# A 96-row GNN, mixer and int8 layer on one core: the mixer's out-projection is placed earlier, the low halves of the split weights go to VectorE alone, and three row additions become accumulating DMAs

### What is the reference?

```python
def _L0_gnn_ref(x, ...):
    q = x @ wq.T + bq
    k = x @ wk.T + bk
    v = x @ wv.T + bv
    q2 = (q @ wiq.T + biq).reshape(N, H, D).transpose(1, 0, 2)
    k2 = (k @ wik.T + bik).reshape(N, H, D).transpose(1, 0, 2)
    v2 = (v @ wiv.T + biv).reshape(N, H, D).transpose(1, 0, 2)
    ...
    scores = jnp.einsum('hnd,hmd->hnm', q2, k2) * scale + mask[None]
    attn = jax.nn.softmax(scores, axis=-1)
    out = jnp.einsum('hnm,hmd->hnd', attn, v2)
    return out.transpose(1, 0, 2).reshape(N, OUT_F) @ wo.T + bo

def _L0_mix_ref(src, ...):
    # linear attention: y = (qf . kv) / (qf . sum(kf)), then the out-projection
    attn_out = _linear_attention(_layer_norm(src, g1, be1), qkv_w, qkv_b, out_w, out_b)
    x = src + attn_out
    h = jax.nn.gelu(_layer_norm(x, g2, be2) @ w1 + b1, approximate=False)
    return x + h @ w2 + b2

xn = _layernorm(x, axis=-1)
x = x + _L0_gnn_ref(xn, ...) + _L0_mix_ref(xn[None], ...)[0]
# _L0_ffn_ref rounds its input by rows and rhs by columns to int8 (scale = absmax / 127)
x = x + _L0_ffn_ref(_layernorm(x, axis=-1)[None], L0_ffn_rhs)[0]
```

### What does the change do?

The out-projection of the mixer (ow) moves from behind v to between q2 and k2, with the second layer norm, its transposes and affine step behind it. All 40 low parts are made on VectorE. The additions of out_b, bo, b2 and of the mixer's rows `y1_rows` become DMAs that accumulate into their target. The scaling of quarters 1 and 3 of `rhs` moves later, the high and low parts of v are made by halves, and the small products of the edge codes move by a few chunks.

```diff
--- before.py
+++ after.py
...
@@ -53,7 +53,7 @@
 DIGIT0 = 80
 
 
-ORDER = ["q", "mk", "mq", "mv", "k", "q2", "k2", "v", "ow", "v2", "w12", "wo"]
+ORDER = ["q", "mk", "mq", "mv", "k", "q2", "ow", "k2", "v", "v2", "w12", "wo"]
...
-POOL_UNITS = (1, 3, 5, 7, 8, 10, 12, 14, 16, 17, 18, 22, 24, 27, 30, 33)
...
-        bo_rows, b2_rows = (rhs_stage[0:N, 0, i * D:(i + 1) * D] for i in range(2))
-        outb_rows = rhs_stage[0:N, 1, 0:D]
-        base_rows, ln2_rows, ln2T = x_rows, bo_rows, lnT
+        base_rows, ln2_rows, ln2T = x_rows, xn_rows, yT
...
-            def low_weights(u0, u1):
-
-                for u in range(u0, u1):
-                    if u in POOL_UNITS:
-                        pool.wait_ge(ev("w_high"), u + 1)
-                        pool.tensor_tensor(w_lo[:, u % PART_BUFS, :], unit(u), w_hi[:, u % PART_BUFS, :], ALU.subtract)\
-                            .then_inc(ev("w_low_pool"), 1)
-
...
-            low_weights(0, UNIT0["ow"])
+
+            pool.wait_ge(ev("ln_done"), 2)
+            pool.wait_ge(ev("xn_tr"), 2)
+            pool.dma_start(xn_rows[:, :], row_vectors[4], accum_op=ALU.add).then_inc(ev("xn_outb"), 16)
+            pool.dma_start(base_rows[:, :], row_vectors[2], accum_op=ALU.add).then_inc(ev("base"), 16)
             pool.wait_ge(ev("edge_ps"), 1)
             pool.dma_start(rhs_stage[:, 0, :], rhs[0]).then_inc(ev("rhs_full0"), 16)
             pool.wait_ge(ev("kf_rows"), 2)
             pool.dma_start(rhs_stage[:, 1, :], rhs[1]).then_inc(ev("rhs_full1"), 16)
-
-            for c in range(4):
+            pool.wait_ge(ev("base"), 16)
+            pool.dma_start(base_rows[:, :], row_vectors[3], accum_op=ALU.add).then_inc(ev("base"), 16)
+
+            for c in range(2):
                 pool.wait_ge(ev("rhs_pmax"), c + 1)
                 pool.partition_all_reduce(ramax[:, c % 2, :], ramax[:, c % 2, :], P,
...
-                if c == 1:
...
-                        pool.wait_ge(ev("rhs_rounded"), i + 1)
-                        pool.dma_start(rhs_stage[:, i, :], rhs[2 + i]).then_inc(ev(f"rhs_full{i}"), 16)
-
-            pool.wait_ge(ev("y_high"), 1)
-            pool.tensor_tensor(y_parts[:, :, 1, 0:N], yT[:, :, :], y_parts[:, :, 0, 0:N], ALU.subtract)\
-                .then_inc(ev("y_low"), 1)
-
-            u0, u1, u2 = (UNIT0[w] for w in ("ow", "v2", "wo"))
-            pool.wait_ge(ev("rhs_rounded"), 4)
-            for i, dst in enumerate((bo_rows, b2_rows, outb_rows)):
-                pool.dma_start(dst, row_vectors[2 + i]).then_inc(ev("row_vectors_loaded"), 16)
-            low_weights(u0, u0 + 4)
-            pool.wait_ge(ev("row_vectors_loaded"), 48)
-            pool.wait_ge(ev("ln_done"), 2)
-            pool.tensor_tensor(xn_rows[:, :], xn_rows[:, :], outb_rows, ALU.add).then_inc(ev("xn_outb"), 1)
-            pool.wait_ge(ev("v_high"), 1)
-            pool.tensor_tensor(v_parts[:, :, 1, 0:N], vT[:, :, :], v_parts[:, :, 0, 0:N], ALU.subtract)\
-                .then_inc(ev("v_low"), 1)
-            low_weights(u0 + 4, u1 + 4)
-            pool.tensor_tensor(base_rows[:, :], x_rows[:, :], bo_rows, ALU.add).then_inc(ev("base"), 1)
-            low_weights(u1 + 4, u1 + 7)
-            pool.wait_ge(ev("base"), 1)
-            pool.tensor_tensor(base_rows[:, :], base_rows[:, :], b2_rows, ALU.add).then_inc(ev("base"), 1)
-            low_weights(u1 + 7, u2 + 2)
-            pool.wait_ge(ev("base"), 2)
+            for i in range(2):
+                pool.wait_ge(ev("rhs_rounded"), i + 1)
+                pool.dma_start(rhs_stage[:, i, :], rhs[2 + i]).then_inc(ev(f"rhs_full{i}"), 16)
+
             pool.wait_ge(ev("y1_rows"), 2)
-            pool.tensor_tensor(base_rows[:, :], base_rows[:, :], y1_rows[:, :], ALU.add).then_inc(ev("base"), 1)
+            pool.wait_ge(ev("base"), 32)
+            pool.dma_start(base_rows[:, :], y1_rows[:, :], accum_op=ALU.add).then_inc(ev("base"), 16)
+            for c in range(2, 4):
+                pool.wait_ge(ev("rhs_pmax"), c + 1)
+                pool.partition_all_reduce(ramax[:, c % 2, :], ramax[:, c % 2, :], P,
+                                          bass.bass_isa.ReduceOp.max).then_inc(ev("rhs_amax"), 1)
 
...
             round_rhs(0)
-            round_rhs(1)
-            drain_T("q2", (0, 1), q2T, "biq", "q2T")
+            act.wait_ge(ev("chunk_done"), chunk_count("q2", 1))
+            add_bias((0, 1), 0, q2T, "biq", "q2T")
             act.wait_ge(ev("yT"), 2)
             A.activation(y_parts[:, :, 0, 0:N], yT[:, :, :], ACT.Copy).then_inc(ev("y_high"), 1)
+            high_weights(16, 20)
+            act.wait_ge(ev("chunk_done"), chunk_count("q2", 3))
+            add_bias((0, 1), 1, q2T, "biq", "q2T")
+            high_weights(20, 24)
+            round_rhs(1)
+            deviation(2)
             act.wait_ge(ev("chunk_done"), chunk_count("k2", 1))
-            add_bias((2, 3), 0, k2T, "bik", "k2T")
+            add_bias((0, 1), 0, k2T, "bik", "k2T")
+            act.wait_ge(ev("chunk_done"), chunk_count("k2", 3))
+            add_bias((0, 1), 1, k2T, "bik", "k2T")
             round_rhs(2)
-            act.wait_ge(ev("chunk_done"), chunk_count("k2", 3))
-            add_bias((2, 3), 1, k2T, "bik", "k2T")
-            round_rhs(3)
-            high_weights(16, 18)
             for g in range(4):
                 act.wait_ge(ev("scores_shifted"), g + 1)
                 hs = group_heads(g)
@@ -425,25 +401,23 @@
                 A.activation(pg, pg, ACT.Exp).then_inc(ev("probs_exp"), 1)
                 if g == 1:
                     act.wait_ge(ev("chunk_done"), chunk_count("v", 1))
-                    add_bias((0, 1), 0, vT, "bv", "vT")
-                    high_weights(18, 19)
-                if g == 2:
-                    high_weights(19, 20)
-                if g == 3:
-                    high_weights(20, 21)
-                    A.activation(warm[:, 3:4], eps[:, :], ACT.Sqrt).then_inc(ev("warm"), 1)
+                    add_bias((2, 3), 0, vT, "bv", "vT")
+                    act.wait_ge(ev("vT"), 1)
+                    A.activation(v_parts[:, 0:TPB, 0, 0:N], vT[:, 0:TPB, :], ACT.Copy).then_inc(ev("v_high"), 1)
+            high_weights(24, 28)
             act.wait_ge(ev("chunk_done"), chunk_count("v", 3))
-            add_bias((0, 1), 1, vT, "bv", "vT")
+            add_bias((2, 3), 1, vT, "bv", "vT")
             act.wait_ge(ev("vT"), 2)
-            A.activation(v_parts[:, :, 0, 0:N], vT[:, :, :], ACT.Copy).then_inc(ev("v_high"), 1)
-            high_weights(21, 24)
+            A.activation(v_parts[:, TPB:KT, 0, 0:N], vT[:, TPB:KT, :], ACT.Copy).then_inc(ev("v_high"), 1)
+            high_weights(28, 29)
             for g in (1, 3):
                 hs = group_heads(g)
                 act.wait_ge(ev("probs_tr"), g + 1)
                 A.activation(probsT[:, hs[0]:hs[-1] + 1:2, :], tiles(4 + g)[0:N, :, :], ACT.Copy)\
                     .then_inc(ev("probsT_odd"), 1)
-            high_weights(24, 32)
-            deviation(2)
+                high_weights(29 + g // 2, 30 + g // 2)
+            high_weights(31, 32)
+            round_rhs(3)
             A.activation(warm[:, 1:2], eps[:, :], ACT.Gelu).then_inc(ev("warm"), 1)
...
-                    if u not in POOL_UNITS:
-                        for i, cs in enumerate(unit_cols(u)):
-                            dve.wait_ge(ev("w_high"), u + 1 + i)
-                            V.tensor_tensor(w_lo[:, u % PART_BUFS, cs], unit(u)[:, cs], w_hi[:, u % PART_BUFS, cs],
-                                            ALU.subtract).then_inc(ev("w_low_dve"), 1)
+                    for i, cs in enumerate(unit_cols(u)):
+                        dve.wait_ge(ev("w_high"), u + 1 + i)
+                        V.tensor_tensor(w_lo[:, u % PART_BUFS, cs], unit(u)[:, cs], w_hi[:, u % PART_BUFS, cs],
+                                        ALU.subtract).then_inc(ev("w_low"), 1)
...
             scale_rhs(0)
-            scale_rhs(1)
 
             for h in range(2):
                 js = slice(TPB * h, TPB * (h + 1))
@@ -691,11 +663,21 @@
             for h in range(2):
                 js = slice(TPB * h, TPB * (h + 1))
                 V.tensor_tensor(yT[:, js, :], tiles(4 + h), negT[:, js, :], ALU.mult).then_inc(ev("yT"), 1)
+            dve.wait_ge(ev("y_high"), 1)
+            V.tensor_tensor(y_parts[:, :, 1, 0:N], yT[:, :, :], y_parts[:, :, 0, 0:N], ALU.subtract)\
+                .then_inc(ev("y_low"), 1)
+            low_weights(16, 24)
+            scale_rhs(1)
+            dve.wait_ge(ev("xn_outb"), 16)
+            for h in range(2):
+                cs = slice(h * HALF, (h + 1) * HALF)
+                dve.wait_ge(ev("chunk_done"), chunk_count("ow", 3))
+                V.tensor_tensor(y1_rows[:, cs], bank[2 + h][0:N, :], xn_rows[:, cs], ALU.add).then_inc(ev("y1_rows"), 1)
+            layer_norm(2, y1_rows[:, :], ln2_rows[:, :], "y1_rows", (1, 2))
             max_rhs(2)
+            affine_T((2, 3), ln2T, "g2", "be2", "ln2_tr", "ln2T")
             max_rhs(3)
```

(94 more changed lines are left out.)

### What did one profiled run look like?

How to read it: one execution, slowest core, us unless ns; L and a number is a source line. 1 busy time by engine, 2 the same in 40 slices (tenths; PEclk the granted TensorE clock), 3 DMA queues, 4 the chain that set the end, 5 groups by cost and what they waited for, 6 DMA issues and landing times.

```text
span 209.3 us, 3463 instructions
## 1 busy us (share of the span) xinstructions
PE 185.9 (89%) x1366; PEld 167.4 (80%) x1366; DVE 175.7 (84%) x240; ACT 91.1 (44%) x136; POOL 80.1 (38%) x49
## 2 busy tenths in 40 slices
PE   7899988999994999999999949996987676699994
PEld 7799956899883999999999949995855454689763
DVE  3789899697896739999949996899899999787874
ACT  2395880227801010166411189526994075174000
POOL 3004894008990030202122006990799949000002
PEclk9999999999999999999999995799999999589999
DMA  5999889978799994884999991988678756000002
GB/s 163 415 424 409 271 338 326 371 271 299 238 349 424 423 418 146 282 304 146 398 424 326 315 349 67 274 335 313 229 274 280 266 194 236 28 3 0 0 0 78
DMA packets 8594, 54.45 MB, mean 260 GB/s; under 512 B 1346, under 2 KB 1730, under 8 KB 2306
## 3 DMA queue, kind: packets, MB, share of 16 engines
q1 hardware_dynamic: 7296, 48.02, 62.6%
q0 software_dynamic: 912, 5.37, 6.9%
q10 hardware_dynamic: 372, 0.85, 1.3%
HBM read 53.85 MB, written 0.39 MB: 259 GB/s over the span
## 4 chain that ended last, share of the span: by engine, by line
DVE 43%; PE 26%; DMA 15%; ACT 7%; issue 6%; SPq 1%; ACTq 0%; DVEq 0%
DVE w_lo L509 13%; DMA ring<-weights 10%; PE bank L851 9%; DMA rhs_stage<-rhs 5%; DVE rhs_stage L662 4%; DVE ramax L649 3%; DVE rinv L660 3%; ACT w_hi L363 3%; DVE kvz L725 3%; PE bank L867 3%; PE bank L868 2%; PE bank L869 2%; PE bank L1068 2%; DVE rhs_stage L665 2%; ACT rhs_stage L369 2%
## 5 line engine op out<-in xcount | busy, mean ns | idle before, releaser
L273 POOL TENSOR_TENSOR w_lo<-ring,w_hi 128x1024 fp32r<-128x1024 f32 x16 | 48.8, 3072 | 19.8 <-ACT w_hi L363 19.7
L509 DVE TENSOR_TENSOR w_lo<-ring,w_hi 128x1024 fp32r<-128x1024 f32 (+2 forms) x25 | 47.9, 1948 | 3.4 <-ACT w_hi L363 3.4
L851 PE MATMUL bank<-xnT,ring 128*128 128x96 f32 x384 | 47.3, 287 | 0.4 <-DMA ring<-weights 0.4
L851 PEld LDWEIGHTS bank<-xnT,ring 128*128 128x128 f32 x384 | 46.5, 203 | 1.2 <-issue 0.6
L363 ACT ACTIVATE w_hi<-ring 128x1024 fp32r<-128x1024 f32 (+2 forms) x41 | 40.5, 1030 | 8.1 <-DMA ring<-weights 4.7
L867 PE MATMUL bank<-w_hi,y_parts 128*128 128x512 f32 x48 | 19.7, 411 | 6.8 <-DVE w_lo L509 6.2
L867 PE MATMUL bank<-w_hi,v_parts 128*128 128x256 f32 (+1 forms) x48 | 16.0, 334 | 3.7 <-DVE w_lo L509 3.4
L868 PE MATMUL bank<-w_lo,y_parts 128*128 128x512 f32 x48 | 18.8, 392 | 0.0
L869 PE MATMUL bank<-w_hi,y_parts 128*128 128x512 f32 x48 | 18.8, 391 | 0.0
L649 DVE TENSOR_REDUCE ramax<-rhs_stage 128x256 f32<-128x2048 f32 x4 | 14.8, 3706 | 4.6 <-DMA rhs_stage<-rhs 4.6
L867 PEld LDWEIGHTS bank<-w_hi,y_parts 128*128 128x128 f32 x48 | 9.0, 188 | 10.9 <-DVE w_lo L509 8.1
(11 more groups left out here) (188 smaller groups left out, 300.9 us busy)
## 6 DMA issues: line engine op xcount, KB each, us to landing
ring<-weights SPq DMA_DIRECT2D x45, 1024.0 KB, 6.9
rhs_stage<-rhs POOLq DMA_DIRECT2D x4, 1024.0 KB, 9.5
rhs_stage<-row_vectors POOLq DMA_DIRECT2D x3, 384.0 KB, 4.6
x_rows<-x_in SPq DMA_DIRECT2D x1, 384.0 KB, 3.4
rhs_stage<-row_vectors ACTq DMA_DIRECT2D x1, 384.0 KB, 8.7
rscale<-row_vectors ACTq DMA_DIRECT2D x1, 384.0 KB, 5.8
out_rows<-xn_rows SPq DMA_DIRECT2D x4, 96.0 KB, 1.7
cols_sb<-cols SPq DMA_DIRECT2D x1, 44.5 KB, 3.9
```

The lines of the kernel that those rows point to most:

```text
L273: pool.tensor_tensor(w_lo[:, u % PART_BUFS, :], unit(u), w_hi[:, u % PART_BUFS, :], ALU.subtract)\
L509: V.tensor_tensor(w_lo[:, u % PART_BUFS, cs], unit(u)[:, cs], w_hi[:, u % PART_BUFS, cs], ALU.subtract).then_inc(ev("w_low_dve"), 1)
L851: ins = T.matmul(tiles(banks[j // TPB])[:, j % TPB, :], slot(w, q)[:, ((j % 2) * KT + k) * P:((j % 2) * KT + k + 1) * P], src[:, k, :], st ...
```

### How long did it take before?

| | |
|---|---|
| median of 3 runs | 218.75 us (209.45, 220.46, 218.75) |
| span of the profiled execution, its own time | 209.3 us |
| mean granted TensorE clock of that execution | 0.967 |
| busy: PE, PEld, DVE, ACT, POOL | 185.9, 167.4, 175.7, 91.1, 80.1 us |
| moved by DMA | 54.45 MB, mean 260 GB/s |

### What happened to the run time?

Slower: a run takes 2.1% more time than it did.

The changed kernel took 216.06 us in the median of 20 runs (212.89 to 222.58), the kernel before 216.58 us (209.45 to 221.85) in as many. So the medians lie 0.2% apart. Among undisturbed runs, of which the kernel before has few (three of its 20 took under 213 us), the ratio is 1.0214, with a 95% interval of 1.0148 to 1.028: slower by 1.5 to 2.8%. The profiled execution of before spans 209.3 us, that of the changed kernel 212.6 us at a mean granted clock of 0.942. Wherever a run is listed with both, its time is 1.7 to 2.8 us longer than its span. By that, the profiled execution of before took some 211 to 212 us (an estimate), and not the 209.45 us beside which it was put.

The account below looks back on a forecast made before the run. TensorE was taken as busiest, paced by VectorE from the first split projection, with only idle time to remove. 209.4 - 7 - 2.8 + 3 + 1 gave about 203.5 us, between 197.5 and 212; faster by over 2% 0.68, within 2% 0.22, slower 0.10.

Parts of the forecast that it names:

- The starting point: Whole kernel: the time before the change, taken as 209.4 us, from which gains were subtracted and losses added.
- Low halves on VectorE alone: Split projections: all forty units on VectorE at 1.14 us, about 46 us; about 7 of TensorE's 9.6 us wait goes.
- The wait of the scores: Scores on TensorE: their 2.8 us wait for the second key projection goes, as ScalarE's rounding no longer precedes the key bias.
- the out-projection's inputs: Out-projection between q2 and k2: inputs are early, and ScalarE and VectorE prepare units faster than TensorE uses them.
- What comes back: Losses set against the gains: 3 us at v2 behind the softmax and 1 us near the start.
- late low weights of v2: At v2: its low weights, listed behind the softmax, come late, costing 3 us or so.
- 1 us for the accumulating DMAs: Near the start: accumulating DMAs compete with the weights, costing about 1 us.
- the way to be slower: Softmax to attention product: late fourth quarter and last scaling hold them over 10 us more, near 214 us; slower given 0.10.
- the fetch of the fourth quarter: Ahead of the softmax: fetched later behind the second scaling, it takes about 9.9 us and VectorE waits for it.

### Why was the prediction wrong?

**The outcome and its main cause.** 203.5 us was forecast, with 212 as the upper end; the changed kernel took 216.06 us in the median against 216.58 of before, and its profiled span was 3.3 us longer. One part of the change gained and the rest gave it back. What gave back most is the new place of the int8 weights' fourth quarter: its scaling on VectorE and its rounding on ScalarE were listed between the low and high parts of v2 and the copies that feed the attention product, and TensorE stood idle there for 11.3 us. With the rounding alone listed later the kernel took 209.0 us and the wait was 4.8 us. With the scaling and rounding left out altogether it took 200.66 us, the wait was gone, and the span was 13.6 us shorter than that of the changed kernel; a kernel with all the work and VectorE's scaling in a better place was not run.

**The starting point.** The sum set out from 209.4 us, the shortest time of before, while the median of its 20 runs is 216.58. That is part of the miss in the median. The rest lies in the change: by the profiled spans the changed kernel is 3.3 us longer (212.6 against 209.3) where the sum made it 5.9 us shorter. TensorE's waits on its lists add up to 20.4 us before and 24.7 us in the changed kernel, 4.3 us more.

**Low halves on VectorE alone: right.** The prediction took GpSimd's subtractions for the cause of VectorE's slow ones, 1.14 us where GpSimd is idle against 1.95 us in the mean, and expected VectorE to carry all 40 units in about 46 us; they took 46.9 us. (The 1.14 us is the share of one such step in the chain; as an instruction it took 1.22 us.) Of the 9.6 us that TensorE waited for these low weights about 7 us were taken off, the rest to stay in the first two split projections. In the changed kernel 2.6 us of such waits are left ahead of v2, all in these two. This part alone, in the old order, took 202.94 us in the median, against 215.53 to 221.4 us of the runs of before beside it (0.929, 0.9167 to 0.9414) and 209.45 us of its shortest; by the profiled spans it gained 8.2 us (209.3 less 201.1), and VectorE's busy time fell from 175.7 to 168.8 us. The low halves in the kernel before, with low halves on VectorE alone, and in the changed kernel (ns: shortest/median/longest):

```profile
L509 DVE TENSOR_TENSOR w_lo<-ring,w_hi x25: 418/1220/3424, 21.3 to 189.4; 128x1024 fp32r<-128x1024 f32 x23, 128x256 fp32r<-128x256 f32 x1, 128x768 fp32r<-128x768 f32 x1
L509 DVE TENSOR_TENSOR w_lo<-ring,w_hi x41: 420/1215/3395, 21.4 to 182.2; 128x1024 fp32r<-128x1024 f32 x39, 128x256 fp32r<-128x256 f32 x1, 128x768 fp32r<-128x768 f32 x1
L482 DVE TENSOR_TENSOR w_lo<-ring,w_hi x41: 418/1215/1227, 21.5 to 192.7; 128x1024 fp32r<-128x1024 f32 x39, 128x256 fp32r<-128x256 f32 x1, 128x768 fp32r<-128x768 f32 x1
```

In the second of these kernels GpSimd still adds rows, and some low halves still take up to 3.40 us; in the changed kernel DMAs add the rows, none takes over 1.23 us, and VectorE's busy time is another 4.8 us lower (164.0 us). The Trainium skill, in "SBUF — State Buffer", section "SBUF: two separate sides", says that a VectorE instruction with two SBUF inputs and a GpSimd instruction that reads SBUF contend for a shared pair of ports, which one of them holds for its whole instruction; the traces agree in that the same subtraction takes 1.22 us in the median and up to 3.42 us in the kernel before, and at most 1.23 us in the changed kernel, where GpSimd does almost no such work.

**The wait of the scores, and the out-projection's inputs: right.** The 2.8 us that the scores waited for the key bias are gone from the changed kernel's waits, and the out-projection ran in its new place from 103.9 to 114.9 us without a wait.

**What comes back: the step that failed.** It was sized at 3 us for late low weights of v2 and 1 us for the accumulating DMAs, and the sum put the steps of the fourth quarter ahead of the attention product at nothing. The trace of the changed kernel has 6.3 us at the start of v2 and 0.9 us inside it in place of the 3, and 11.3 us ahead of the attention product in place of nothing: 18.4 us. No run shows the 1 us. Three things were misread:

- The sum followed VectorE's list past the softmax only to the first low weights. The last scaling was named as part of the way to be slower, with a time near 214 us, at a chance of 0.10; it was in the diff, in the middle of the path, and should have stood in the sum. That rival was right in the place and size of the wait (over 10 us at the attention product), though not in its reason, a fourth quarter fetched late.
- ScalarE's list was not followed at all in that stretch. Its rounding waits 7.3 us for VectorE's scaling, takes 3.9 us, and a table load of 1.28 us follows, all ahead of the high parts of the next two units, the first of wo. VectorE's low halves wait for these parts, and VectorE's own copy stands behind them. So one wait crossed from VectorE to ScalarE and back before TensorE could go on. Listing the rounding later took 6.5 us off the wait with nothing else changed.
- The wait cost more than its length. TensorE's granted clock was 0.50 of 2.4 GHz from 182.5 to 188 us behind it, and the next two products took 5.70 us; in the run without the wait they took 3.09 us at 1.00.

**A reason that was given and did not happen.** The prediction let VectorE wait for the fetch of the fourth quarter ahead of the softmax. In the trace the maximum over it starts at 129.0 us with no idle time before it; the quarter was there (with its scaling and rounding left out, VectorE did wait 1.6 us for it). The softmax is late because VectorE does the fourth maximum and third scaling first, until 138.2 us, and because ScalarE's first exponential stands behind the rounding of the third quarter and a table load until 143.5 us, for which VectorE waits 2.5 us. Moving the fourth maximum and third scaling behind the first four low halves of v2, and that rounding behind the high parts of v2, cut the first wait of v2 from 6.3 to 1.4 us, and the span was 214.5 us: the delay was only handed on, to a new wait of 7.7 us in the middle of v2.

**What stays open.** The out-projection's new place and the accumulating DMAs were not run apart, so what either is worth by itself is not shown. The profiles show no lead for the new order: the kernel with only the low halves changed starts v2, with the out-projection done, at 154.10 us, the changed kernel at 154.22. From there to the attention product the first takes 19.5 us and the changed kernel 28.3; these 8.8 us and the 2.6 us of the lower clock behind them make up 11.4 of the 11.5 us by which their spans differ (201.1 and 212.6 us). Earlier, at the start of the projection k, the changed kernel is 3.2 us behind (66.6 against 63.4), with 2.6 us of waits for low weights that the other does not have there. So these are not owed to VectorE's making all the low halves, as the prediction had it; whether the accumulating DMAs or the moved edge products cause them was not tried. Nor was the new order tried with all the work in and VectorE's scaling in a better place.

### What carries over to other kernels?

When work is moved, go through the list of every engine in the stretch where it lands, not only of the one that it runs on: a step that nothing near it needs still delays all that is listed behind it, and a helper that ends on another engine carries the delay across and back. When slack work must go somewhere, compare the place in which it stood before: here it had run under two projections that did not depend on it, at the price of the 2.8 us that the scores waited, and the new place, on the path, cost 11.3 us. Splitting elementwise work between GpSimd and VectorE is worth a test against VectorE alone; here the kernel with the split took 209.45 to 221.85 us, and without it 201.98 to 206.12.

### What did the runs show of the hardware?

The accumulating DMAs were slow to land. From the lists of DMA issues (KB each, median us from issue to landing), of the changed kernel:

```profile
x_rows<-row_vectors POOLq DMA_DIRECT2D x2, 384.0 KB, 14.7
...
xn_rows<-row_vectors POOLq DMA_DIRECT2D x1, 384.0 KB, 9.2
...
x_rows<-ln_rows POOLq DMA_DIRECT2D x1, 384.0 KB, 11.4
```

The plain loads of the same rows from the same queue took 4.6 us in the kernel before; the stretches differ, so how much of it is the adding was not measured apart. No engine's list of waits names them; whether they slowed the transfers beside them is not shown. Switching ScalarE's tables shows as 1.28 us each time, on the path ahead of the second layer norm's deviation, the first exponential of the softmax and the first weight copies of wo. The Trainium skill, in "ScalarE: Activation LUTs", section "What ACT_TABLE_LOAD costs", gives 1283 ns for one load and about 1380 ns of drain with it; the trace agrees on the load and shows no drain beside it: ScalarE's rounding ends at 176.95 us, the load runs from 176.97 to 178.25, and the next step starts at 178.26.
